# Gate and up products of a feed forward in float16 halves instead of fp32r halves

**Trace summary.** How to read it: one execution, slowest core, us unless ns; L and a number is a source line. 1 busy time by engine, 2 the same in 40 slices (tenths; PEclk the granted TensorE clock), 3 DMA queues, 4 the chain that set the end, 5 groups by cost and what they waited for, 6 DMA issues and landing times.

```text
span 1608.3 us, 30457 instructions
## 1 busy us (share of the span) xinstructions
PE 1528.2 (95%) x10720; PEld 1278.0 (79%) x10720; DVE 1103.5 (69%) x2509; ACT 1121.8 (70%) x2207; POOL 954.8 (59%) x913
## 2 busy tenths in 40 slices
PE   6978999999999999999999999999978999999997
PEld 5866788888788888887888888888866778888875
DVE  6976777888787778887788888888875332323344
ACT  5777888878888887887888888888866553221144
POOL 2666867778677777776877878778722221111134
PEclk9999999999999999999999999999998999999999
DMA  8779999999999999999999999999988001101022
GB/s 278 258 164 209 189 209 194 207 210 185 205 191 205 187 205 204 189 212 202 186 198 193 184 197 184 200 193 186 190 220 294 27 27 40 40 1 41 1 79 105
DMA packets 661096, 268.85 MB, mean 167 GB/s; under 512 B 608432, under 2 KB 619184, under 8 KB 658768
## 3 DMA queue, kind: packets, MB, share of 16 engines
q1 hardware_dynamic: 660944, 266.90, 78.8%
HBM read 69.70 MB, written 29.36 MB: 62 GB/s over the span
## 4 chain that ended last, share of the span: by engine, by line
PE 73%; DMA 7%; DVE 6%; POOL 5%; ACT 4%; SPq 3%; issue 3%; POOLq 0%; ACTq 0%; DVEq 0%
PE s_ps L1076 20%; PE x_ps L163 16%; PE f_ps L163 13%; PE o_ps L1090 12%; PE fd_ps L163 6%; DMA qs<-q_raw 5%; PE x_ps L1099 1%; POOL qf L1680 1%; SPq L877 1%; POOL qs L1677 1%; POOL q_low L1687 1%; DMA pt<-pk 1%; PE x_ps L1107 1%; PE f_ps L1034 1%; PE a_ps L163 1%
## 5 line engine op out<-in xcount | busy, mean ns | idle before, releaser
L1521 DVE SCALAR_TENSOR_TENSOR pk<-s_ps,pk 128x512 f16<-128x512 f32 (+7 forms) x512 | 380.7, 752 | 119.1 <-ACT pk L1293 117.8
L1285 ACT ACTIVATE s_ps<-s_ps,nbias 128x512 f32<-128x512 f32 (+7 forms) x512 | 364.6, 719 | 61.7 <-DVE nbias L1508 57.7
L1508 DVE CUSTOM_DVE_ANT_0 s_ps<-s_ps,far_sb 128x512 f32<-128x512 f32 (+7 forms) x512 | 385.7, 761 | 29.2 <-PE s_ps L1076 28.4
L1293 ACT ACTIVATE pk<-s_ps 128x512 f16<-128x512 f32 (+7 forms) x512 | 327.3, 655 | 19.5 <-DMA pt<-pk 11.2
L1090 PEld LDWEIGHTS o_ps<-lat,pt 128*128 128x128 f16 x4608 | 266.7, 97 | 66.4 <-issue 61.5
L1090 PE MATMUL o_ps<-lat,pt 128*128 128x130 f16 x4608 | 307.9, 220 | 9.0 <-ACT o_norm L1302 6.4
L1076 PE MATMUL s_ps<-k_high,q_high 128*128 128x512 f32 (+3 forms) x768 | 285.2, 371 | 17.6 <-POOL q_low L1687 9.4
L1677 POOL TENSOR_TENSOR qs<-qs,sin_q 64x512 f32<-64x512 f32 x128 | 164.4, 1285 | 185.4 <-DMA qs<-q_raw 180.1
L1076 PE MATMUL s_ps<-k_low,q_high 128*128 128x512 f32 (+3 forms) x768 | 257.3, 342 | 0.0
L1718 POOL TENSOR_TENSOR mid_low<-mid,mid_high 128x512 fp32r<-128x512 f32 (+1 forms) x44 | 56.8, 1290 | 296.5 <-ACT mid_high L1382 296.5
L1076 PE MATMUL s_ps<-k_high,q_low 128*128 128x512 f32 (+3 forms) x768 | 220.8, 341 | 0.0
(11 more groups left out here) (142 smaller groups left out, 2614.1 us busy)
## 6 DMA issues: line engine op xcount, KB each, us to landing
weff_in<-weff SPq DMA_DIRECT2D x64, 256.0 KB, 3.4
qs<-q_raw SPq DMA_DIRECT2D x256, 64.0 KB, 2.6
weff<-weff_sb SPq DMA_DIRECT2D x8, 1024.0 KB, 5.3
wo_sb<-wo SPq DMA_DIRECT2D x16, 512.0 KB, 4.9
m_fold<-m_in SPq DMA_DIRECT2D x8, 1024.0 KB, 7.4
m_in<-m_fold SPq DMA_DIRECT2D x8, 1024.0 KB, 6.4
xin<-x SPq DMA_DIRECT2D x16, 256.0 KB, 4.4
wqn_sb<-wqn SPq DMA_DIRECT2D x8, 512.0 KB, 6.1
```

Of the source, the lines that this page charges most:

```text
L1285: e.activation(M.scores_of(i), M.scores_of(i), ACT.Exp, bias=M.nbias[:, i % 4:i % 4 + 1], scale=-1.0).then_inc(S.exp)
L1293: e.activation(M.halves_of(i)[:, :, 0, :], M.tiles_of(i), ACT.Copy, scale=P_SCALE).then_inc(S.p_high)
L1508: e.tensor_tensor_reduce(out=s, in0=s, in1=M.far_sb[:, SEQ - width:SEQ], scale=1.0, scalar=3e38, op0=ALU.add, op1=ALU.min, accum_out=M.nbi ...
L1521: e.scalar_tensor_tensor(out=M.halves_of(i)[:, :, 1, :], in0=M.tiles_of(i), scalar=P_SCALE, in1=M.halves_of(i)[:, :, 0, :], op0=ALU.mult, ...
```

**Timings so far.**

| | before |
|---|---|
| time, median of 3 runs | 1614.83 us (1613.89 to 1616.1) |
| profiled execution, span | 1608.3 us |
| TensorE matmul (PE) busy | 1528.2 us, 95%, 10720 instructions |
| TensorE weight load (PEld) busy | 1278.0 us, 79% |
| VectorE (DVE) busy | 1103.5 us, 69% |
| ScalarE (ACT) busy | 1121.8 us, 70% |
| GpSimd (POOL) busy | 954.8 us, 59% |

**Computes.**

```python
def _qlinear(x, w_int, scale):
    w = w_int.astype(x.dtype) * scale
    return jnp.einsum('bsd,hd->bsh', x, w)
# DIM = 512, HIDDEN = 1376
x_gate = _qlinear(x, w_gate, scale_gate)
x_up = _qlinear(x, w_up, scale_up)
x_mid = jax.nn.silu(x_gate) * x_up
x_out = _qlinear(x_mid, w_down, scale_down)
# around it:
x = x + _layernorm(_L0_attn_ref(_layernorm(x), ...))
x = x + _layernorm(_L0_ffn_ref(_layernorm(x), ...))
```

**Change tried.** The tokens' halves and the gate and up weights' halves become float16. The tokens are multiplied by 2^10 and the integer weights by 2^-16 when they are split, in place of the weights' scale; the scale, with 2^6, is applied behind the products: in the Silu of gate, and in the multiplication of up by gate. The down products stay in fp32r. Unused buffers (`room_...`) fill the freed space.

```diff
--- before.py
+++ after.py
@@ -111,6 +111,7 @@
 
 
 P_SCALE, L_SCALE = 2.0 ** 15, 2.0 ** 12
+X_SCALE, W_SCALE = 2.0 ** 10, 2.0 ** -16
 
 LATW = P + 2
 DMA = 16
@@ -227,7 +228,7 @@
         self.op, self.sum_first, self.sum_more = new("op_mm"), new("sum_first"), new("sum_more")
         self.attn_out = ring("attn_out", JT)
 
-        self.scales_in = new("scales_in")
+        self.scales_in, self.unscale = new("scales_in"), new("unscale_done")
         self.gu_in, self.d_in = ring("gu_in", 2), ring("d_in", FG)
         self.w_high, self.w_low = ring("w_high", 3), ring("w_low", 3)
 
@@ -396,16 +397,26 @@
 
         def transposed():
             n = len(self.ft_high)
-            self.ft_high.append(sb(ctx, f"ft_high{n}", [P, KD, TB], F32R))
-            self.ft_low.append(sb(ctx, f"ft_low{n}", [P, KD, TB], F32R))
-
+            self.ft_high.append(sb(ctx, f"ft_high{n}", [P, KD, TB], F16))
+            self.ft_low.append(sb(ctx, f"ft_low{n}", [P, KD, TB], F16))
+
+        def weights():
+            n = len(self.gu_high)
+            self.gu_high.append(sb(ctx, f"gu_high{n}", [P, 2, KD * FG * P], F16))
+            self.gu_low.append(sb(ctx, f"gu_low{n}", [P, 2, KD * FG * P], F16))
+            self.fd_high.append(sb(ctx, f"fd_high{n}", [P, FG * DM], F32R))
+            self.fd_low.append(sb(ctx, f"fd_low{n}", [P, FG * DM], F32R))
+
+        self.gu_high, self.gu_low, self.fd_high, self.fd_low = [], [], [], []
         transposed()
+        sb(ctx, "room_tokens", [P, KD * TB])
         self.f_xin = [sb(ctx, "f_xin0", [P, TT, DM])]
-        self.fw_high = [sb(ctx, "w_high0", [P, 3, KD * FG * P], F32R)]
-        self.fw_low = [sb(ctx, "w_low0", [P, 3, KD * FG * P], F32R)]
+        weights()
+        sb(ctx, "room_weights", [P, KD * FG * P * 2])
         self.f_acc = [sb(ctx, "f_acc0", [P, TT, DM])]
         self.w_raw = sb(ctx, "w_raw", [P, 3, KD * FG * P], I32)
         self.scale = sb(ctx, "scale", [P, 3])
+        self.unscale = sb(ctx, "unscale", [P, 2])
         self.f_stats = sb(ctx, "f_stats", [P, 3, NT, 6])
         self.f_mv = sb(ctx, "f_mv", [P, 3, NT, 2])
         self.f_dev = sb(ctx, "f_dev", [P, 3, NT])
@@ -417,8 +428,7 @@
         self.mid = sb(ctx, "mid", [P, 2, TB])
         self.mid_high = sb(ctx, "mid_high", [P, 2, FG, TB], F32R)
         self.mid_low = sb(ctx, "mid_low", [P, 2, FG, TB], F32R)
-        self.fw_high.append(sb(ctx, "w_high1", [P, 3, KD * FG * P], F32R))
-        self.fw_low.append(sb(ctx, "w_low1", [P, 3, KD * FG * P], F32R))
+        weights()
         for _ in range(1, NTB):
             transposed()
         self.f_acc += [sb(ctx, f"f_acc{n}", [P, TT, DM]) for n in range(1, NTB)]
@@ -428,6 +438,11 @@
         self.d_ps = [pb(ctx, f"fd_ps{i}") for i in range(2)]
         self.last_banks = self.d_ps + self.ft_ps
         self.g_ps, self.u2_ps = early[1::-1], early[:1:-1]
+
+    def split_of(self, r, n):
+        if n == 2:
+            return self.fd_high[r][:, :], self.fd_low[r][:, :]
+        return self.gu_high[r][:, n, :], self.gu_low[r][:, n, :]
 
     def down_bank(self, g, i):
         return self.last_banks[i % TT] if g == LAST and i >= NT - TT else self.d_ps[DOWN[g, i] % 2]
@@ -1155,8 +1170,7 @@
         if n >= 2:
             w.wait_ge(S.mid, n - 1)
         for which, bank, done in ((0, M.g_ps[b], S.gate_mm), (1, M.u2_ps[b], S.up_mm)):
-            wh = w_views(M.fw_high[r][:, which, :], g, which)
-            wl = w_views(M.fw_low[r][:, which, :], g, which)
+            wh, wl = (w_views(half, g, which) for half in M.split_of(r, which))
             cols = slice(k * P, k * P + rows)
             pairs = []
             for d in range(KD):
@@ -1171,8 +1185,7 @@
     def down(g, i):
         tb, t, hw = i // TT, i % TT, hidden(g)[1]
         r, m = g % 2, BLOCKS.index((g, tb)) % 2
-        wh = w_views(M.fw_high[r][:, 2, :], g, 2)
-        wl = w_views(M.fw_low[r][:, 2, :], g, 2)
+        wh, wl = (w_views(half, g, 2) for half in M.split_of(r, 2))
         w.wait_ge(S.mid_low, UNIT_OF[g, tb] + 1)
         w.wait_ge(S.w_low[2], g + 1)
         if tb == NTB - 1 and g >= LAST - 1:
@@ -1351,8 +1364,10 @@
                 w.wait_ge(S.down, DOWN[g - 2, NT - 1] + 1)
             else:
                 w.wait_ge(S.pv, NJ // 2)
-            e.activation(M.fw_high[r][0:rows, n, s], M.w_raw[0:rows, n, s], ACT.Copy,
-                         scale=M.scale[0:rows, n:n + 1]).then_inc(S.w_high[n])
+            high, _ = M.split_of(r, n)
+            e.activation(high[0:rows, s], M.w_raw[0:rows, n, s], ACT.Copy,
+                         scale=W_SCALE if n < 2 else M.scale[0:rows, n:n + 1]
+                         ).then_inc(S.w_high[n])
 
     def attention_over():
         for j in TILES[:-4:-1]:
@@ -1364,8 +1379,8 @@
         tok = slice(i % TT * P, (i % TT + 1) * P)
         w.wait_ge(S.ft, i + 1)
         e.activation(M.ft_high[i // TT][:, :, tok],
-                     M.ft_ps[i % 2][:, :].rearrange("p (k t) -> p k t", k=KD), ACT.Copy
-                     ).then_inc(S.ft_high)
+                     M.ft_ps[i % 2][:, :].rearrange("p (k t) -> p k t", k=KD), ACT.Copy,
+                     scale=X_SCALE).then_inc(S.ft_high)
 
     def gate_up(g, tb, k):
         rows = min(P, hidden(g)[1] - k * P)
@@ -1374,7 +1389,9 @@
         w.wait_ge(S.gate_mm, n + 1)
         if n >= 2:
             w.wait_ge(S.mid, n - 1)
-        e.activation(M.gate[0:rows, b, :], M.g_ps[b][0:rows, :], ACT.Silu).then_inc(S.silu)
+        w.wait_ge(S.unscale, 1)
+        e.activation(M.gate[0:rows, b, :], M.g_ps[b][0:rows, :], ACT.Silu,
+                     scale=M.unscale[0:rows, 0:1]).then_inc(S.silu)
         w.wait_ge(S.mid, n + 1)
         if at >= 2:
             g0, tb0 = BLOCKS[at - 2]
@@ -1579,19 +1596,26 @@
     def turn_tile(i):
         tok = slice(i % TT * P, (i % TT + 1) * P)
         w.wait_ge(S.ft_high, i + 1)
-        e.tensor_tensor(M.ft_low[i // TT][:, :, tok],
-                        M.ft_ps[i % 2][:, :].rearrange("p (k t) -> p k t", k=KD),
-                        f32(M.ft_high[i // TT][:, :, tok]), ALU.subtract).then_inc(S.ft_low)
+        e.scalar_tensor_tensor(out=M.ft_low[i // TT][:, :, tok],
+                               in0=M.ft_ps[i % 2][:, :].rearrange("p (k t) -> p k t", k=KD),
+                               scalar=X_SCALE, in1=M.ft_high[i // TT][:, :, tok],
+                               op0=ALU.mult, op1=ALU.subtract).then_inc(S.ft_low)
 
     def split_weights(g, n):
         r = g % 2
+        if (g, n) == (0, 0):
+            w.wait_ge(S.scales_in, 3 * DMA)
+            e.tensor_scalar(M.unscale[:, :], M.scale[:, 0:2], 1.0 / (X_SCALE * W_SCALE), None,
+                            ALU.mult).then_inc(S.unscale)
         parts = w_parts(g, n)
         before = w_count(g - 1, n)
         for k, (rows, s) in enumerate(parts):
             w.wait_ge(S.w_high[n], before + k + 1)
+            high, low = M.split_of(r, n)
             ins = e.scalar_tensor_tensor(
-                out=M.fw_low[r][0:rows, n, s], in0=M.w_raw[0:rows, n, s],
-                scalar=M.scale[0:rows, n:n + 1], in1=f32(M.fw_high[r][0:rows, n, s]),
+                out=low[0:rows, s], in0=M.w_raw[0:rows, n, s],
+                scalar=W_SCALE if n < 2 else M.scale[0:rows, n:n + 1],
+                in1=high[0:rows, s] if n < 2 else f32(high[0:rows, s]),
                 op0=ALU.mult, op1=ALU.subtract)
         ins.then_inc(S.w_low[n])
 
@@ -1603,8 +1627,10 @@
         w.wait_ge(S.up_mm, n + 1)
         if n >= 2:
             w.wait_ge(S.mid_low, n - 1)
-        e.tensor_tensor(M.mid[0:rows, b, :], M.u2_ps[b][0:rows, :], M.gate[0:rows, b, :], ALU.mult
-                        ).then_inc(S.mid)
+        w.wait_ge(S.unscale, 1)
+        e.scalar_tensor_tensor(out=M.mid[0:rows, b, :], in0=M.u2_ps[b][0:rows, :],
+                               scalar=M.unscale[0:rows, 1:2], in1=M.gate[0:rows, b, :],
+                               op0=ALU.mult, op1=ALU.mult).then_inc(S.mid)
 
     def down(g, i):
         if g == 0:
```

**Effect.** The edit saved 0.62% of the run time.

| | before | after |
|---|---|---|
| time, median | 1614.83 us (7 runs, 1609.22 to 1619.74) | 1602.71 us (7 runs, 1596.76 to 1609.07) |
| ratio to before | | 0.9938, 95% interval 0.9919 to 0.9956 |
| profiled span | 1608.3 us | 1600.9 us |
| PE busy | 1528.2 us | 1516.6 us |
| PEld busy | 1278.0 us | 1187.0 us |

The medians differ by 12.1 us; by the ratio the kernel became 0.6% faster (0.4 to 0.8%), clear of the noise. The two profiled executions differ by only 7.4 us: the one after the change reached its first gate product 3.7 us later. That lies in attention, which varies from one execution to the next: in the profiles of this case the first gate product starts anywhere between 1213.0 and 1220.0 us.

The account below looks back on a forecast made before the run. The prediction took TensorE to bound the feed forward: about 900 gate and up products, shortened from 230 ns to 221 or 215.5, give 8 to 13 us, about 12 us off in sum, so 1602.5 us, between 1598 and 1609.

Parts of the forecast that it names:

- TensorE alone sets the end of the feed forward: Feed forward, 1350 to 1450 us: TensorE busy without a gap at clock 1.00, other engines 33, 26 and 15 us of 100.
- A float16 product of 512 columns takes 215.5 to 221 ns in place of 230: Gate and up products: at most 221 ns by 0.432 ns a column, 215 to 216 if 2 ns do not grow with columns.
- fp32r costs 8% more for each column: TensorE's reading of operands: fp32r 0.469 ns a column at 384 columns, float16 0.432 at 130, some 8% more for fp32r.
- The two prices of fp32r, 227 and 233 ns, were taken as one average: Gate and up products before the change: 48 in 10.88 to 11.20 us, 227 to 233 ns each, entered as 230.
- The weight load, hidden before, adds nothing: Feed forward: loading of weights, 81 us of 100, was hidden before and adds nothing.
- About 900 of 1056 products count, 12 us in all: Gate and up products: some 150 before 1270 us give back little; about 900 remain, gaining 8 to 13 us.
- The scales ride on instructions with room: Scales move into existing instructions on engines with room; one added instruction works on 128x2 values ahead of the first block.
- The way to the other side, a clock that falls: Feed forward: granted clock falls from 1.00 to 0.93, 17 us more over 240 us, time 1620 us; chance of slower 0.05.

**Why the prediction was right.**

The prediction said 1602.5 us (1598 to 1609); 1602.71 was measured. The agreement to 0.2 us is luck: the 95% interval of the ratio is some 6 us wide, and the prediction's own steps gave a gain of 8 to 13 us. Its steps:

**TensorE alone sets the end of the feed forward: right.** In both traces it is busy for all of 1350 to 1450 us at a granted clock of 1.00, which is 2.4 GHz, and the chain of waits there is products only.

**A float16 product of 512 columns takes 215.5 to 221 ns in place of 230: right.** The prediction took the lower figure from float16 products of 130 columns in attention, which stand 56 ns apart: 54 ns of columns and 2 ns that are paid once. Measured were 10.38 us for 48, 216.3 ns, against 229.7 ns on average before. The Trainium skill, "TensorE: Matmul & The Clock Gate", section "Back-to-back issue gap", gives N / 2.4 + 2.5 ns for the isolated gap of a matmul of N columns on a warm array, by which 512 columns take 216 ns; the trace agrees. The same section speaks of 131 ns a matmul of 512 columns in a stream of loads and products; this stream has 216, and the measurement decides.

**The main cause is the type of the operands.** With everything of the change but the type, the kernel took 1616.06 us (ratio to before 1.0024, 1.0003 to 1.0044), and 48 products 10.88 to 11.24 us. With the type alone, scales left in the weights, it took 1603.91 us (0.9943, 0.9921 to 0.9966), and 48 products 10.38 us. The exact integer weights, whose low halves are zero, and the scales behind the products have no part in the gain. The type changes how the operands are read and also halves their bytes; no run separates the two.

**fp32r costs 8% more for each column: this step was wrong as a mechanism.** It was read from one distance at one width, 384 columns, 180 ns apart; the distance behind it in the trace is 170 ns. Over 512 columns the types differ by 6%. Cut to 256 columns, fp32r products took 119.9 ns where they take 226.7 at 512: 13.2 and 13.3 ns above the columns at 2.4 GHz, a cost of each matmul, not of its columns. Only among the products that took 233.3 ns at 512 columns did a part grow with the width (118.6 ns at 256). The sum survived, since the width does not change here, the price before was read from products of 512 columns, and float16's own 2 ns were taken from a float16 row.

**The two prices of fp32r, 227 and 233 ns, were taken as one average: harmless for the sum, but a second cause lay in it.** In the kernel before they go with the addresses of the two operands: 226.7 ns where weights and tokens begin at the same offset from a multiple of 512 bytes, some 233 where the offsets are 128 and 256. With all operands of the feed forward at the same offset (384 unused bytes ahead of one buffer, still fp32r), the products of 128-wide tiles in the steady stretch took 226.7 ns, and the kernel 0.9981 of before (0.9966 to 0.9997). So of the 13.4 ns that the change takes off a product, this placement alone could have given 3.0; 10.4 belong to the type. Float16 products take 216.3 ns in every group. The down products, which the prediction put at 233 ns throughout, have the two prices too, 5.44 and 5.60 us for 24.

**The weight load, hidden before, adds nothing: right.** The load fell from 188 to 98 ns. It is not shown to be where float16 saves: fp32r products, of which 10 in 12 used half the weight columns and so loaded in 134 ns, stood 230 ns apart on average, no nearer to 216. What in fp32r costs the 10.4 ns a matmul is not settled.

**About 900 of 1056 products count, 12 us in all: right in size.** All 1056 at 13.4 ns are 14.2 us. From the first gate product to the end the traces differ by 395.3 - 384.2 = 11.1 us. Of this 6.9 us fall where TensorE has no gap: 11 pieces of 48 gate and up products lost 7.1 us, and the down products between them gained 0.2. In the 240 products ahead of them, where TensorE waits for tokens and for other engines, the shorter products should give 3.2 us; from the full piece at 1246.13 us to that at 1337.83 the kernel before took 91.7 us, the changed one 90.0 at the same steps, so 1.7 us came through. The first 96 products gave 0.4 us, and the last 192, with what follows them, 2.1.

**The scales ride on instructions with room: right.** Silu went from 597 to 687 ns and up times gate from 692 to 750, 44 of each. With the type alone, where both kept their old length, the feed forward took 385.3 us, no less than with the scales behind (384.2). The kernel with all but the type was slower than before by 0.03 to 0.44%, so a cost of up to some us isn't excluded, though a part of it is placement.

**The way to the other side, a clock that falls: did not come.** The granted clock is 1.00 in the steady stretches after the change and 0.93 from 1200 to 1270 us, as before. Where the types change, the second product of the new type starts 0.45 us after the last of the old one, the sum of two ordinary distances.

**What to carry to other kernels.**

Where TensorE is busy without a gap, read the distance between starts, not the duration of a matmul (380 against 392 ns here, which shows little), and multiply it by the count. In such a stretch float16 halves in place of fp32r halves took 13.4 ns off each product of 512 columns, some 6%; a width or an engine that waits changes that share. If the halves must stay fp32r, look at the addresses first: here 384 unused bytes gave 5.2 us of feed forward in one trace, and 0.03 to 0.34% of the kernel's time over ten runs.

**What was not expected of the hardware.**

fp32r products have more than one speed by the placement of their operands, at the same clock: 226.7 ns (544 cycles of 2.4 GHz for 512 columns) where both begin at the same offset from a multiple of 512 bytes, up to 233.3 ns (560 cycles) where one begins 128 and the other 256 bytes past it. "Same or different" is not the whole rule: with the weights at 224 and the tokens at 288 bytes, products took some 229 ns at one time and 233 at another. Further offsets were not mapped. The part that fp32r pays for each matmul at its lower price, 13.2 to 13.3 ns above the columns, compares with 2.7 to 2.9 ns in float16.
